# A fused four-block transformer pass on one core: quantiser scale by one product, down projection by token halves, first-half norm moments one block earlier

**Profiler page.** One profiled execution on the slowest core, in us unless ns is written; L12 is line 12 of the kernel. 1 busy time (PEld: TensorE's weight loads), 2 busy tenths in 40 slices (PEclk: granted clock), 3 DMA queues, 4 the chain that ended last, 5 costly groups with the idle time before them and its releaser, 6 DMA issues.

```text
span 890.9 us, 20191 instructions
## 1 busy us (share of the span) xinstructions
PE 715.8 (80%) x7198; PEld 363.1 (41%) x7198; DVE 673.1 (76%) x1415; ACT 522.6 (59%) x664; POOL 239.3 (27%) x232
## 2 busy tenths in 40 slices
PE   3599999849008378737899999999999999999997
PEld 2334444323006166523344444444444444444443
DVE  7678887177987858755778888888888888888861
ACT  4206777636750434441477767677676776767775
POOL 3333326010001013353323323132332323323100
PEclk9559999959558579955899999999999999999999
DMA  6122220006100221002122222222222222222200
GB/s 185 36 73 57 59 71 4 1 10 103 30 0 1 72 75 41 3 1 73 50 61 64 62 67 52 64 55 60 65 53 70 54 61 58 54 76 51 68 3 7
DMA packets 89153, 45.65 MB, mean 51 GB/s; under 512 B 12744, under 2 KB 87048, under 8 KB 89098
## 3 DMA queue, kind: packets, MB, share of 16 engines
q1 hardware_dynamic: 89098, 44.93, 20.3%
HBM read 4.30 MB, written 1.84 MB: 7 GB/s over the span
## 4 chain that ended last, share of the span: by engine, by line
PE 36%; DVE 10%; issue 5%; ACT 3%; DVEq 1%; ACTq 0%
PE ps_av L876 13%; PE ps_sc L836 8%; DVE row_max L988 6%; PE ps_mx L851 3%; PE ps_pj L824 3%; PE ps_pj L797 3%; PE ps_pj L815 2%; ACT attn_av L922 2%; PE ps_pj L825 2%; PE ps_pj L788 2%; DVE attn_o L1015 1%; DVE rden L1006 1%; PE ps_pj L804 1%; DVE rden L1013 1%; PE ps_pj L770 1%
## 5 line engine op out<-in xcount | busy, mean ns | idle before, releaser
L988 DVE TENSOR_REDUCE row_max<-ps_mx 128x2 f32<-128x512 f32 x640 | 407.3, 683 | 90.4 <-PE ps_mx L851 87.3
L976 ACT ACTIVATE prob<-ps_sc 128x1024 f32<-128x1024 f32 x320 | 327.6, 1024 | 153.6 <-PE ps_sc L836 152.8
L851 PE MATMUL ps_mx<-region 62*128 62x256 bf16 x1280 | 221.6, 282 | 13.3 <-DVE row_max L988 11.5
L876 PE MATMUL ps_av<-prob,v_aug 128*32 128x256 f32 x2560 | 204.5, 391 | 11.5 <-ACT attn_av L922 10.1
L836 PE MATMUL ps_sc<-region 64*128 64x256 bf16 x1280 | 204.2, 273 | 0.0
L836 PEld LDWEIGHTS ps_sc<-region 64*128 64x128 bf16 x1280 | 95.9, 94 | 136.2 <-issue 79.5
L1060 POOL TENSOR_TENSOR unit_work<-unit_work,zero_col 128x512 bf16<-128x512 f32 x40 | 41.9, 1047 | 365.8 <-ACT unit_work L955 365.8
L851 PEld LDWEIGHTS ps_mx<-region 62*128 62x128 bf16 x1280 | 86.2, 95 | 50.9 <-DVE row_max L988 41.9
L876 PEld LDWEIGHTS ps_av<-prob,v_aug 128*32 128x32 f32 x2560 | 51.3, 107 | 72.2 <-issue 47.7
L1066 POOL TENSOR_TENSOR unit_work<-unit_work 128x512 bf16<-128x512 f32 x40 | 47.2, 1180 | 3.1
L1062 POOL TENSOR_TENSOR unit_work<-unit_work 128x512 f32<-128x512 f32 x40 | 46.6, 1166 | 3.1
(11 more groups left out here) (278 smaller groups left out, 1007.8 us busy)
## 6 DMA issues: line engine op xcount, KB each, us to landing
region<-unit_work SPq DMA_DIRECT2D x528, 64.0 KB, 2.0
prob<-unit_work SPq DMA_DIRECT2D x24, 64.0 KB, 2.4
v_aug<-unit_work SPq DMA_DIRECT2D x24, 64.0 KB, 2.4
region<-max_split SPq DMA_DIRECT2D x80, 8.0 KB
out<-x_normed SPq DMA_DIRECT2D x8, 128.0 KB, 1.8
mlstm_rows<-m_a_parts SPq DMA_DIRECT2D x1, 384.0 KB, 2.4
mlstm_rows<-m_m_parts SPq DMA_DIRECT2D x1, 384.0 KB, 2.4
region<-ctx_tok_T SPq DMA_DIRECT2D x24, 8.0 KB
```

The source lines that it names most:

```text
L851: mm = pe.matmul(t.ps_mx[:, half % 2, hl * S:(hl + 1) * S], t.qs[low:low + MAX_ROW, columns(j2, at + qt * P, P)], t.ks[low:low + MAX_ROW, ...
L876: mm = pe.matmul(t.ps_av[hl * QUAD:(hl + 1) * QUAD, g // 2 * S:(g // 2 + 1) * S], v_aug, t.prob[:, s % 4, hl * S:(hl + 1) * S], start=(odd ...
L976: act.activation(t.prob[:, s % 4, :], t.ps_sc[:, s % 2, :], ACT.Exp).then_inc(prob, 1)
L988: v.tensor_reduce(t.mx[:, j % 2, o, 2 * pair:2 * pair + 2, qt], t.ps_mx[:, half % 2, :].rearrange("p (h k) -> p h k", h=2), AX_X, ALU.max) ...
```

**Old kernel.**

| what | value |
|---|---|
| median of three runs | 894.21 us (893.45 to 894.44) |
| profiled execution, its own time | 893.02 us |
| its span | 890.9 us |
| mean granted TensorE clock | 0.889 of full |
| TensorE matmul busy | 715.8 us (80%) |
| VectorE busy | 673.1 us (76%) |
| ScalarE busy | 522.6 us (59%) |
| GpSimd busy | 239.3 us (27%) |

**Task.**

```python
x = x + xattn(_layernorm(x), ctx, ctx, mask, ...)      # 16 heads
x = x + ffn(_layernorm(x), w_gate, w_up, w_down)
x = x + mlstm(_layernorm(x), ctx, ctx, ...)            # 8 heads, 256 x 256 gated causal scores
x = x + moe_attention(_layernorm(x), ...)              # 4 experts, top 2 per token

def ffn(x, w_gate, w_up, w_down):
    def act_qdq(x):
        scale = jnp.maximum(jnp.max(jnp.abs(x)) / (2.0 ** 15 - 1.0), 1e-12)
        return jnp.clip(jnp.round(x / scale), -2.0 ** 15, 2.0 ** 15 - 1.0) * scale
    x = act_qdq(x)
    up = act_qdq(x @ lpbq_dequant(w_up).T)
    gate = act_qdq(x @ lpbq_dequant(w_gate).T)
    sig = fixed_qdq_u16(jax.nn.sigmoid(gate))
    gate = act_qdq(gate * sig)
    o = act_qdq(gate * up)
    return o @ lpbq_dequant(w_down).T
```

**Change tried.** A quantiser's peaks go through one TensorE product per column: the column is repeated 128 times as the stationary operand and multiplied with the identity, so that every partition receives all 128 peaks, and VectorE takes the maximum on all partitions at once. The half chunks of the down projection are ordered by token half first. The moments of tiles 0 to 7 of three norms (f1, m1, ln3), with their GpSimd power, are computed in the block ahead: in the last two units of the first attention, after the second residual addition of the feed-forward, and ahead of the last mLSTM batch's ending. For f1 the normalisation of these tiles moves ahead as well. In ln3 GpSimd's fill of 128 x 4096 words now comes behind its power instead of ahead of it. Changes of indices and semaphore names are left out of the diff.

```diff
 NORM_STEPS = 2 * NORM_HALF + 2 * HALF
 
-def norm_vector(v, t, v_done, p_done, dst=None, between=None):
-
-
-
-    mean, var = t.moments[:, :, 0:1], t.moments[:, :, 1]
-    halves = [range(h * HALF, (h + 1) * HALF) for h in range(2)]
-    for h, tiles in enumerate(halves):
-        cols = slice(h * HALF, (h + 1) * HALF)
-        for n in tiles:
-            v.bn_stats(t.bn[:, n, :], t.x[:, n, :]).then_inc(v_done, 1)
-        for k, n in enumerate(tiles):
-            v.wait_ge(v_done, h * NORM_HALF + k + 1)
-            v.bn_aggr(t.moments[:, n, :], t.bn[:, n, :]).then_inc(v_done, 1)
-        v.wait_ge(v_done, h * NORM_HALF + 2 * HALF)
-        v.tensor_scalar(t.rstd[:, cols], var[:, cols], LN_EPS, None, ALU.add).then_inc(v_done, 1)
+def norm_stats(v, t, v_done, h, base):
+
+
+    for n in range(h * HALF, (h + 1) * HALF):
+        v.bn_stats(t.bn[:, n, :], t.x[:, n, :]).then_inc(v_done, 1)
+    for k in range(HALF):
+        n = h * HALF + k
+        v.wait_ge(v_done, base + k + 1)
+        v.bn_aggr(t.moments[:, n, :], t.bn[:, n, :]).then_inc(v_done, 1)
+    cols = slice(h * HALF, (h + 1) * HALF)
+    v.wait_ge(v_done, base + 2 * HALF)
+    v.tensor_scalar(t.rstd[:, cols], t.moments[:, cols, 1], LN_EPS, None, ALU.add).then_inc(v_done, 1)
+
+
+def norm_apply(v, t, v_done, p_done, h, dst=None):
+
+    v.wait_ge(p_done, h + 1)
+    for n in range(h * HALF, (h + 1) * HALF):
+        out, src = t.xn[:, n, :], t.x[:, n, :]
+        if dst:
+            out, src = dst(n), src.rearrange("p (h d) -> p h d", h=H2)
+        v.tensor_scalar(out, src, t.moments[:, n, 0:1], t.rstd[:, n:n + 1], ALU.subtract, ALU.mult).then_inc(v_done, 1)
+
+
+def norm_vector(v, t, v_done, p_done, dst=None, stats=(0, 1), between=None):
+
+    for h in stats:
+        norm_stats(v, t, v_done, h, h * NORM_HALF)
     if between:
         between()
-    for h, tiles in enumerate(halves):
-        v.wait_ge(p_done, h + 1)
-        for n in tiles:
-            out, src = t.xn[:, n, :], t.x[:, n, :]
-            if dst:
-                out, src = dst(n), src.rearrange("p (h d) -> p h d", h=H2)
-            v.tensor_scalar(out, src, mean[:, n, :], t.rstd[:, n:n + 1], ALU.subtract, ALU.mult).then_inc(v_done, 1)
-
-
-def norm_gpsimd(pool, t, v_done, p_done):
     for h in range(2):
+        norm_apply(v, t, v_done, p_done, h, dst)
+
+
+def norm_gpsimd(pool, t, v_done, p_done, halves=(0, 1), base=None):
+    for h in halves:
         cols = slice(h * HALF, (h + 1) * HALF)
-        pool.wait_ge(v_done, (h + 1) * NORM_HALF)
+        pool.wait_ge(v_done, (h + 1) * NORM_HALF if base is None else base)
         pool.tensor_tensor(t.rstd[:, cols], t.rstd[:, cols], t.neghalf[:, cols], ALU.pow).then_inc(p_done, 1)
 
 def norm_block(nc, t, name, dst):
 
     filled, v_zeros = t.sem(f"{name}_filled"), t.sem(f"{name}_v_zeros")
-    v_done, p_done, pe_done = t.sem(f"{name}_dve"), t.sem(f"{name}_pow"), t.sem(f"{name}_T")
+    v_done, p_done, pe_done = t.ln3_done, t.ln3_pow, t.sem(f"{name}_T")
     sc = t.ps_sc[:, :, :].rearrange("p a n -> p (a n)")
     with nc.Block() as block:
         @block.vector
         def _(v):
-            norm_vector(v, t, v_done, p_done)
+            norm_vector(v, t, v_done, p_done, stats=(1,))
             v.wait_ge(pe_done, 2)
             v.tensor_copy(dst[:, 1024:2048], sc[:, 1024:2048])
 
         @block.gpsimd
         def _(pool):
+            norm_gpsimd(pool, t, v_done, p_done, (1,))
+            pool.wait_ge(p_done, 2)
             under_q = fills(t)[0]
             fill(pool, under_q, filled, 0)
             pool.wait_ge(filled, 1)
-            norm_gpsimd(pool, t, v_done, p_done)
-            pool.wait_ge(p_done, 2)
             pool.wait_ge(v_zeros, 1)
...
@@ -1033,6 +1046,12 @@
                 for s in range(SLOTS):
                     if s == SLOTS // 2 and isinstance(u, int) and u == -3:
                         cfg.extra.vector(v)
+                    if cfg.static_batches and isinstance(u, int) and s == 6:
+                        if u == N - 2:
+                            wait_units(v, combined, COMB, N // 2)
+                            norm_stats(v, t, t.f1_done, 0, 0)
+                        if u == N - 1:
+                            norm_apply(v, t, t.f1_done, t.f1_pow, 0)
                     if s == 1 and unit_valid(u + 1):
                         split_max()
                     if s == 3 and unit_valid(u - 1):
@@ -1072,6 +1091,7 @@
                 for n in (N - 2, N - 1):
                     wait_buf(pool, stacked, DMA_IN, n, n % NBUF)
                 cfg.pool_end(pool)
+                norm_gpsimd(pool, t, t.f1_done, t.f1_pow, (0,))
 
         @block.sync
         def _(sp):
@@ -1140,25 +1160,27 @@
 
     pe.wait_ge(q.v_done, n)
-    pe.transpose(t.ps_pj[0:1, 0:P], src, t.ident[:, :]).then_inc(q.pe_done, 1)
-    pe.wait_ge(q.v_done, n + 1)
-    pe.matmul(t.ps_pj[:, 0:1], t.ones[0:1, :], q.top[:, :], start=True, stop=True).then_inc(q.pe_done, 1)
-
-
-def scale_vector(v, t, q, col, n, m=0, waiting=None):
-
-
-    cols = slice(col, col + 1)
+    cols = src.shape[1]
+    for c in range(cols):
+        mm = pe.matmul(t.ps_pj[:, c * P:(c + 1) * P], src[:, c:c + 1].to_broadcast([P, P]), t.ident[:, :],
+                       start=True, stop=True)
+    mm.then_inc(q.pe_done, 1)
+
+
+def scale_vector(v, t, q, col, n, m=0, waiting=None, cols=1):
+
+
+    at = slice(col, col + 1)
     if waiting:
         waiting(0)
     v.wait_ge(q.pe_done, m + 1)
-    v.tensor_reduce(q.top[:, :], t.ps_pj[0:1, 0:P], AX_X, ALU.max).then_inc(q.v_done, 1)
+    v.tensor_reduce(q.top[:, :], t.ps_pj[:, 0:cols * P], AX_X, ALU.max).then_inc(q.v_done, 1)
     if waiting:
         waiting(1)
-    v.wait_ge(q.pe_done, m + 2)
-    v.tensor_scalar(q.scale[:, cols], t.ps_pj[:, 0:1], 1.0 / Q16, 1e-12, ALU.mult, ALU.max).then_inc(q.v_done, 1)
+    v.wait_ge(q.v_done, n + 1)
+    v.tensor_scalar(q.scale[:, at], q.top[:, :], 1.0 / Q16, 1e-12, ALU.mult, ALU.max).then_inc(q.v_done, 1)
     v.wait_ge(q.v_done, n + 2)
-    v.reciprocal(q.inv[:, cols], q.scale[:, cols]).then_inc(q.v_done, 1)
+    v.reciprocal(q.inv[:, at], q.scale[:, at]).then_inc(q.v_done, 1)
     v.wait_ge(q.v_done, n + 3)
 
...
-        shared = dict(top=sb("f_top", [1, 1]), scale=sb("f_scale", [P, 5]),
+        shared = dict(top=sb("f_top", [P, 1]), scale=sb("f_scale", [P, 5]),
...
+        q = QuantStage(v_done=t.f1_done, pe_done=t.sem("f1_pe"), **shared)
...
-                norm_vector(v, t, q.v_done, p_done)
+                xn = t.xn[:, :, :].rearrange("p n d -> p (n d)")
+                norm_stats(v, t, q.v_done, 1, NORM_HALF + HALF)
+                v.tensor_reduce(peak[:, 0:1], xn[:, 0:TOK // 2], AX_X, ALU.max, apply_absolute_value=True)
+                norm_apply(v, t, q.v_done, p_done, 1)
                 v.wait_ge(q.v_done, NORM_STEPS)
-                xn = t.xn[:, :, :].rearrange("p n d -> p (n d)")
-                v.tensor_reduce(peak[:, 0:1], xn, AX_X, ALU.max, apply_absolute_value=True).then_inc(q.v_done, 1)
-                scale_vector(v, t, q, X_Q, N_MAX)
+                v.tensor_reduce(peak[:, 1:2], xn[:, TOK // 2:TOK], AX_X, ALU.max, apply_absolute_value=True
+                                ).then_inc(q.v_done, 1)
+                scale_vector(v, t, q, X_Q, N_MAX, cols=2)
                 n = N_MAX + SCALE_STEPS
...
-                norm_gpsimd(pool, t, q.v_done, p_done)
+                norm_gpsimd(pool, t, q.v_done, p_done, (1,), 2 * NORM_HALF + HALF)
...
                 for n in range(NT):
-                    pe.wait_ge(q.v_done, NORM_STEPS - NT + n + 1)
+                    if n >= HALF:
+                        pe.wait_ge(q.v_done, NORM_STEPS - NT + n + 1)
                     mm = pe.transpose(sc[:, n * P:(n + 1) * P], t.xn[:, n, :], t.ident[:, :])
                     if n % 8 == 7:
                         mm.then_inc(x_T, 1)
-                scale_tensor(pe, t, q, peak[:, 0:1], N_MAX)
+                scale_tensor(pe, t, q, peak[:, 0:2], N_MAX)
...
-        halves = [(f, half) for f in range(FC) for half in range(2)]
+        halves = [(f, half) for half in range(2) for f in range(FC)]
...
                 pe.wait_ge(out_done, 2 * NTL)
-                for f in range(FC):
-                    for n in range(NT):
-                        if n % HALF == 0:
-                            pe.wait_ge(steps["o_n"], 2 * f + n // HALF + 1)
-
+                for k, (f, half) in enumerate(halves):
+                    pe.wait_ge(steps["o_n"], k + 1)
+                    for n in range(half * HALF, (half + 1) * HALF):
                         mm = pe.matmul(banks[n // 4][:, n % 4 * D:(n % 4 + 1) * D], at(tmp, f)[:, n * P:(n + 1) * P],
                                        t.wdown[:, f, :], start=(f == 0 and n % 4 == 0), stop=(f == FC - 1 and n % 4 == 3))
                         if f == FC - 1 and n % 4 == 3:
...
                     v.wait_ge(down_done, g + 1)
                     v.tensor_tensor(t.x[:, 4 * g:4 * g + 4, :], t.x[:, 4 * g:4 * g + 4, :],
```

(52 more changed lines are left out.)

**After the run.** Run time went down by 0.75%.

The changed kernel takes 886.94 us (median of four runs, 885.9 to 888.47) against 894.17 us; the ratio is 0.9925, 95% interval 0.9912 to 0.9937, which is 5.6 to 7.9 us saved. The profiled execution took 888.47 us, span 886.3 us: it is 1.5 us slower than the median.

A forecast was written before the change was run, and what follows sets the result against it. VectorE's serial work between block boundaries was taken to set the end where the change acts, TensorE only in the down projection. Savings of 3.5 + 1.8 + 2.3 - 0.3 = 7.3 us gave 886.9 us, range 883.4 to 889.6.

The forecast's parts named there:

- The norm ahead of the quantiser (f1): In the feed-forward's norm block, moving first-half moments and normalising ahead ends the peak near 187.6 instead of 191.17: 3.5 us saved.
- The scales: In the quantisers, dropping the second product and its 0.67 us idle saves 1.8 us: three f2 scales 0.5 each, f1's 0.3.
- The down projection and the mLSTM's norm: Reordering the down products alone saves nothing, but leaves VectorE room for m1's first moments, so m1 saves 2.3 us.
- The last norm (ln3): ln3 loses 2.3 us of moments and 0.65 idle; fill and normalising taking turns gives back almost all: 0.3 us lost.
- The forecast alternative: In ln3, if GpSimd's fill and the normalising overlap, 2.9 us are saved and the time is about 883.8 us.
- The feared loss, TensorE at half clock in the products: Down, gate and up products fall to half clock after altered pauses: some 13 us added, about 900; slower overall given 0.02.

**Why the prediction was right, and where it only came out right.**

**Main cause.** The kernel became 7.2 us faster (894.17 to 886.94 us, interval 5.6 to 7.9), for the most part because serial VectorE work was taken out of two blocks in which it set the end, and put where VectorE waited for TensorE. In the profiled executions these blocks became 3.2 and 2.4 us shorter. In the block of the feed-forward's norm and quantiser the last peak is ready 7.54 us after the block's start instead of 11.11; the whole block lasted 13.80 us instead of 17.01. With that part put back it lasted 16.48 us and the kernel took 888.83 us. In the mLSTM's norm the stretch to the transposed tiles went from 9.97 to 7.54 us; with only those moments put back it was 9.97 again and the kernel took 889.82 us.

**The norm ahead of the quantiser (f1): 3.5 us predicted, 3.57 measured.** The sum was that half of 4.6 us of moments, half of 4.2 us of normalising and half of 2.3 us of peak leave the path, less what waits for the power. That is the order which the rows after the change show: moments, the first peak under GpSimd's power, 0.64 us of waiting for it, 2.14 us of normalising, 1.22 us of peak. Added up as they were written, the terms (2.3 + 1.65 + 2.1 + 1.15) end 0.3 us sooner than the 187.6 us that the prediction gave; it did not name this rest, and in the trace the gaps around the power and a slightly longer peak fill it.

**The scales: 1.8 us predicted, 0.4 measured. This step missed.** The prediction took the second product and its 0.67 us wait as gone and allowed 0.1 to 0.2 us for the wider weights. In fact a product with 128 columns of weights took 0.80 us where the transposition with one column took 0.37. That was at the output scale, in a stretch with a granted clock of 0.50 (1.2 GHz), and its chain shrank from 1.80 to 1.59 us. Of the products' four scales, three lie on the path, and their chains gained 0.31, 0.21 and 0.22 us where 0.5 each was forecast. In the norm's block the two columns of peaks need two products of 1.22 us together and a maximum over 256 values, and that chain grew from 1.80 to 2.16 us, where 0.3 us of gain was forecast. With the new scale alone (one column everywhere) put into the kernel before, it took 893.63 us, a ratio of 0.9999 (0.9983 to 1.0015).

**The down projection and the mLSTM's norm: nothing and 2.3 us predicted, nothing and 2.43 measured.** The prediction was that the new order of the products saves nothing by itself but leaves VectorE room for the first moments. The order by token halves does not shorten the products (13.17 us before, 13.1 to 13.8 with it); from the first of them to the mLSTM's first product it took 14.22 us before, 14.82 after the change, and 14.1 to 14.5 in three more kernels with the new order. What the order does is that it completes the first two sums earlier, so that 2.4 us of moments fit while TensorE works on the second half. With the moments early but the old order put back the kernel took 889.58 us: the last addition ended 15.9 us after the first product instead of 14.5, and GpSimd's power 0.5 us after that. From the first product to the transposed tiles in the mLSTM's norm it took 24.19 us before, 24.40 with the order alone, 24.31 with the moments alone and 22.36 with both. Order and moments are one measure; neither was worth anything here without the other.

**The last norm (ln3): 0.3 us lost predicted, 0.04 lost measured.** The prediction was that the moments and a wait of 0.65 us leave this block and that GpSimd's fill, taking turns with the normalisations, gives almost all of it back; its own figures (2.3 + 0.65 - 3.52) make 0.57 us lost, and it did not say why it took 0.3. In the trace the normalisations began 3.04 us sooner and took 3.08 us longer. So 2.3 us of moments left this block and nothing came of it, because GpSimd's 3.52 us fill, which used to run beside the moments, now came in the middle of the normalisations. The normalisation that began with the fill took 3620 ns and the one behind it 3425 ns, both until the fill's end, where the median of the sixteen is 340 ns. The prediction read this from one row of the kernel before, a tensor_scalar of 128 x 8 that took 1.28 us and ended with the fill. With the fill ahead of the power again and the moments still early, ln3 shrank from 11.66 to 9.59 us and the kernel took 884.93 us. The forecast alternative, that fill and normalising overlap and 2.9 us are saved, did not happen. The Trainium skill, page "SBUF — State Buffer", section "Who interferes with whom", calls the port pair that VectorE and GpSimd share an exclusive lock, taken by a tensor_scalar in a two-port mode and held for a whole instruction. For the fill the trace agrees: the instruction that met it waited for all of its 3.52 us, rather than all sixteen running slower, and with the fill ahead the moments kept their 1.65 us beside it. For the power it does not: eight normalisations beside it took 337 to 341 ns each, and the power itself took 1.84 us against 1.65 beside moments. So which GpSimd instructions hold VectorE up has to be measured, and only the fill did so here. That the normalisations run in a two-port mode is not shown by any run.

**The sum.** The terms as the traces show them are 3.57 (norm ahead of the quantiser), 0.38 (the four scales: 0.31 + 0.21 + 0.22 - 0.36), 2.43 (mLSTM's norm) and -0.04 (last norm), together 6.3 us, against 7.3 predicted and 7.2 measured by medians. That the predicted 886.9 us met the 886.94 us to a tenth is partly luck: one term was 1.4 us too large, and the medians lie 0.9 us beyond the sum of the read terms. That rest is not assigned to any stage. The block of the feed-forward's products shows how little a single execution says of it: its scales gained 0.74 us, yet it took 86.27 us instead of 85.86, as the gate and up products up to the first scale took 14.9 us instead of 14.4 and the down products 13.78 instead of 13.17. Stretches that the change does not touch differ by as much between single executions: the time up to the feed-forward's norm was 179.8 to 181.6 us, the expert attention 493.2 to 494.4.

**The feared loss, TensorE at half clock in the products, did not come.** The prediction feared that 13.17 us of down products might fall to half clock, as if they ran at full clock from the start. They do not: they start at half clock before and after the change (0.65 of full over their first 6.6 us before, 0.55 after), and rise to full at a moment that differs from execution to execution, with 13.1 to 13.8 us in all.

**What to carry to other kernels.**

Cut a serial norm at its halves and look for the wait in the block ahead that can hold the first half; work moved there is free only if that wait lies before the block's last result, so the order of the products may have to change with it. When a long GpSimd fill and VectorE's tensor_scalars have to share a stretch, put the fill beside the moments, which it did not hold up here: the same two pieces of work in the other order were worth 2.0 us. An exchange of two small TensorE steps for one wider one should be priced at the clock of that stretch, and for each column of peaks: one such product took 0.80 us at half clock and 0.38 at full, two took 1.22.

**What the runs showed of the hardware that was not expected.**

- A product of 128 columns of f32 weights and 128 moving columns took 0.80 us at a granted clock of 0.50, a transposition of a single column 0.37. At a granted clock of 1.00 (the gate's scale, between up products) they took 0.38 and 0.27.
- The stall from the fill falls as a whole on the tensor_scalar that meets it, 3620 ns, and on the one behind it, 3425 ns, where 340 is the median. GpSimd's power, which ran beside eight others, held none of them up (337 to 341 ns each).
- In executions of kernels with the same code in that part, the time from start to the feed-forward's norm differed by 1.8 us (179.84 to 181.64), a quarter of the effect measured here. The difference arose in the preparation (42.22 and 44.45 us). Single spans can't be compared without cutting them into stages.
